# Where a one-core attention and feed-forward kernel starts and ends: fewer groups ahead of the scores, two queues for the first stacks, part of the last product before the last sums

### Which function is being tuned?

```python
xn = layernorm(x)                                   # per token, no weights
q  = einsum('bnhd,hed->bnhe', xn.reshape(B,N,16,16), Wq)   # queries = keys = values
s  = softmax(einsum('bnhe,bmhe->bhnm', q, q) / 16**-0.5) @ q
s  = s.reshape(B,N,256) @ Wp.T + bp
h  = square(relu(xn @ W_fc.T))                      # 1024 values
y  = h @ W_proj.T
g  = silu(spike_count(y) / 5)                       # five steps of a thresholded leaky sum
out = x + s * g
```

### Which lines change?

Batch 0: FC0 to FC3 are computed ahead, FC4 to FC7 become pieces in turns 0 to 5, and Y0 and Y1 stand in turns 4 to 13 (they stood in turns 0 to 10). FC0 to FC7 of batch 0 use other banks. Relus of FC2 to FC7 of batch 0 move from ACT to DVE. Batch 1's x is loaded behind stack group 0 (it stood behind group 3), and its layer norm statistics begin at turn 0.6 (2.0). XT0 and XT1 stand in turns 6 and 7 (8 and 9). Of the first stack's DMAs ACT issues the six q loads of the odd heads, ahead of its first relu. In every batch, the wait for `c_out` stands behind the q loads of a stack group instead of ahead of all, and the two c loads are its last. In batches 0 to 14 `split_sums` and `turn_sums` of pair 1 get the times 25.30 and 25.31. At the end, pair 0 of PROJ2 and PROJ3 (six matmuls each) runs before the last sums, pair 1 (six each) behind them, and the last store is two DMAs of 256 KB. In batch 0 the new turns hold:

```diff
+AHEAD = 4
+def bank_of(kind, k, first):
+    return (k + 2) % 3 if first and kind == FC and k < KF else BANK[kind][k]
 def stretches(first, last):
-    return (0, 0, 12, 29, 40) if first else (0, 9, 18, 27, 36) if last else (0, 9, 20, 30, 40)
+    return (0, 4, 14, 29, 40) if first else (0, 9, 18, 27, 36) if last else (0, 9, 20, 30, 40)
...
     if first:
-        early = [[], []]
-        second = [[(0, Y, 0), (0, Y, 1), (0, FC, 8)], [(0, Y, 1), (0, Y, 0), None]]
+        early = [[(0, FC, k) for k in range(AHEAD, KF)], [None] + [(0, FC, k) for k in range(AHEAD, KF - 1)]]
+        second = [[(0, Y, 0), (0, FC, 8), (0, Y, 1)], [(0, FC, 7), (0, Y, 1), (0, Y, 0)]]
...
-    ahead = [(0, FC, k) for k in range(KF)] if first else []
+    ahead = [(0, FC, k) for k in range(AHEAD)] if first else []
...
+        def stack_parts(odd, at):
+            parts, base = q_scratch.rearrange("(i w) s e n -> w s e i n", w=2)[odd], BASES[odd]
+            return [(stack[base + row:base + row + DH, at, :], parts[part, :, at, :])
+                    for stack, order in ((key_stack, (0, 0, 1)), (query_stack, (0, 1, 0))) for row, part in zip((0, 16, 33), order)]
...
                     wait_apart(sp, s.q_out, b * 64 + 64)
-                    wait_apart(sp, s.c_out, b * 16 + 16)
-                def load_stack(b, g):
+                def load_stack(b, g, odds=(0, 1)):
...
+                        for dst, src in stack_parts(odd, at):
+                            sp.dma_start(dst, src).then_inc(s.stack_in[g], 16)
+                    wait_apart(sp, s.c_out, b * 16 + 16)
+                    for odd, base in enumerate(BASES):
                         sp.dma_start(query_stack[base + 32:base + 33, at, :],
...
-                for g in range(NG):
+                load_stack(0, 0, (0, 1) if exact else (0,))
+                load_x(1)
+                for g in range(1, NG):
                     load_stack(0, g)
...
-                store_out(B - 1, 1)
-                sp.wait_ge(s.out_done, B * 32)
+                for part in range(2):
+                    sp.wait_ge(s.comb_set, (B - 1) * 4 + 3 + part)
+                    sp.dma_start(out_v[B - 1, :, 4 + 2 * part:6 + 2 * part, :], x_out[:, 2 * part:2 * part + 2, :]).then_inc(s.out_done, 16)
+                sp.wait_ge(s.out_done, B * 32 + 16)
...
+                for (kind, k), free in zip(TAIL, ((s.y_set, B * 4), (s.s_set, (B - 1) * 4 + 2))):
+                        pe.wait_ge(*free)
+                        pe.wait_ge(s.res_set, (B - 1) * 8 + 6)
+                        tail_pair(k, 0)
                 sums(B - 1, 2 * STEPS - LAG, 2 * STEPS)
...
-                    whole_group(B - 1, (B - 1) % 2, kind, k, aux[BANK[kind][k]])
+                        pe.wait_ge(s.res_set, B * 8)
+                        tail_pair(k, 1).then_inc(s.pe_done[PROJ], 1)
...
                     nc.scalar.activation(w_p16[:, 0, :, :], fold_bank, ACT.Copy, scale=WS).then_inc(wp_split, 1)
-                    for k in range(KF):
+                    act.wait_ge(s.q_out, 64)
+                    for dst, src in stack_parts(1, slice(0, G // 2)):
+                        act.dma_start(dst, src).then_inc(s.stack_in[0], 16)
+                    for k in range(2):
                         relu_ahead(k)
...
-                        (stats_at, stats_by), (apply_at, apply_by) = ((2.0, 0.4), (5.4, 0.35)) if first else ((4.4, 0.55), (9.3, 0.5))
+                        (stats_at, stats_by), (apply_at, apply_by) = ((0.6, 0.3), (3.0, 0.3)) if first else ((4.4, 0.55), (9.3, 0.5))
...
-                                wait_for = {-1: 1.1, 1: 0.8, 3: 3.4 if not last else 1.0, 5: 2.3}[unit]
+                                wait_for = {-1: 1.1, 1: 0.8, 3: 3.9 if not last else 1.0, 5: 2.3}[unit]
...
-                        tasks.append((5.0 if first else 8.6, inv_std, (b + 1,)))
+                        tasks.append((2.8 if first else 8.6, inv_std, (b + 1,)))
```

More of the change, by code:

```diff
@@ L173, in plan @@
                     at += COLUMNS[kind]
-        opened = {pair[1][0]} if n != 1 or not first else set()
+        opened = {pair[1][0]}
         for at, rows, group, i in sorted(pieces):
@@ L190, in plan @@
         if n == 1:
-            whole = [(XT, k, (8 if first else 11) + k) for k in range(2)]
+            whole = [(XT, k, (6 if first else 11) + k) for k in range(2)]
         if n == 2:
@@ L401, in in_general @@
         def in_general(eng, run):
-            eng.wait_ge(bounded.out_done, B * 32)
+            eng.wait_ge(bounded.out_done, B * 32 + 16)
             eng.wait_ge(flag_set, 1)
@@ L455, in load_stack @@
                             for half in range(NH):
-                                sp.dma_start(q_rows[half][base:base + DH, at, :], rows[:, :, half * HALF:(half + 1) * HALF]) \
+                                sp.dma_start(q_rows[half][BASES[odd]:BASES[odd] + DH, at, :], rows[:, :, half * HALF:(half + 1) * HALF]) \
                                     .then_inc(s.stack_in[g], 16)
                             continue
[L459 to L463, removed]
+                        for dst, src in stack_parts(odd, at):
+                            sp.dma_start(dst, src).then_inc(s.stack_in[g], 16)
+                    if exact:
+                        return
+                    wait_apart(sp, s.c_out, b * 16 + 16)
+                    for odd, base in enumerate(BASES):
                         sp.dma_start(query_stack[base + 32:base + 33, at, :],
@@ L515, in body @@
                         load_checks()
-                    if not last:
+                    if not last and not first:
                         load_x(b + 1)
@@ L724, in bank_free @@
                         offset, kind, k = group
-                        bank = BANK[kind][k]
+                        bank = bank_of(kind, k, first and offset == 0)
                         before, of, which = holder[bank]
@@ L738, in side @@
                             bank_free(piece[:3])
-                        bank = aux[BANK[kind][k]]
+                        bank = aux[bank_of(kind, k, first and offset == 0)]
                         if rows is None:
```

31 lines of the change are left out of this document (20 added, 11 removed).

### What does the profiler show before the change?

How to read it: one execution, slowest core, us unless ns; L and a number is a source line. 1 busy time by engine, 2 the same in 40 slices (tenths; PEclk the granted TensorE clock), 3 DMA queues, 4 the chain that set the end, 5 groups by cost and what they waited for, 6 DMA issues and landing times.

```text
span 2506.2 us, 67856 instructions
## 1 busy us (share of the span) xinstructions
PE 2425.4 (97%) x25532; PEld 1015.3 (41%) x25532; DVE 1529.3 (61%) x2573; ACT 2004.6 (80%) x2129; POOL 729.3 (29%) x681
## 2 busy tenths in 40 slices
PE   5999999999999999999999999999999999999996
PEld 2334344443444434344343444434444344443443
DVE  5456565666656676566765656666566765667664
ACT  3888788787888878788787887878888787887885
POOL 5123221333222333222332223332123332223420
PEclk8999999999999999999999999999999999999999
DMA  4011120211202021030211202112020210302200
GB/s 123 30 49 56 36 86 18 66 40 47 75 18 78 28 61 60 19 103 11 58 55 35 87 19 65 40 48 74 19 78 27 61 61 18 103 10 58 73 18 28
DMA packets 61504, 127.63 MB, mean 51 GB/s; under 512 B 15873, under 2 KB 17154, under 8 KB 58754
## 3 DMA queue, kind: packets, MB, share of 16 engines
q1 hardware_dynamic: 61186, 123.25, 15.9%
HBM read 89.11 MB, written 34.08 MB: 49 GB/s over the span
## 4 chain that ended last, share of the span: by engine, by line
PE 90%; DVE 5%; issue 2%; ACT 2%; POOL 1%; DMA 0%; DVEq 0%; SPq 0%; POOLq 0%; ACTq 0%
PE acc L644 37%; PE scores L671 21%; PE aux L565 14%; PE aux L556 12%; PE aux L571 2%; PE aux L547 2%; ACT e L833 2%; PE aux L613 2%; DVE acc_t L995 1%; DVE q_hi L884 1%; PE aux L625 1%; DVE q_lo L886 1%; DVE r L943 0%; DVE res L1004 0%; DVE acc_t L993 0%
## 5 line engine op out<-in xcount | busy, mean ns | idle before, releaser
L833 ACT ACTIVATE e<-scores 128x1024 f32<-128x1024 f32 x2048 | 1960.8, 1025 | 440.8 <-PE scores L671 435.7
L644 PE MATMUL acc<-e,v_ones 128*32 128x512 f32 (+1 forms) x10240 | 1013.3, 513 | 2.1 <-issue 1.4
L671 PE MATMUL scores<-query_stack,key_stack 49*128 49x512 f16 x4096 | 687.4, 383 | 16.2 <-ACT e L833 10.0
L1209 POOL TENSOR_TENSOR r_squared<-r 128x512 f32<-128x512 f32 x256 | 266.5, 1041 | 967.3 <-DVE r L943 954.1
L644 PEld LDWEIGHTS acc<-e,v_ones 128*32 128x32 f32 x10240 | 267.5, 109 | 449.8 <-issue 369.9
L565 PE MATMUL aux<-w_proj,h_t 64*128 64x256 f16 x6144 | 445.2, 270 | 4.0 <-issue 4.0
L556 PE MATMUL aux<-xn_t,w_fc 64*128 64x512 f16 x2976 | 439.5, 376 | 1.2 <-issue 1.2
L671 PEld LDWEIGHTS scores<-query_stack,key_stack 49*128 49x128 f16 x4096 | 164.2, 93 | 612.9 <-ACT e L833 508.0
L565 PEld LDWEIGHTS aux<-w_proj,h_t 64*128 64x128 f16 x6144 | 335.1, 94 | 107.8 <-issue 5.1
L1212 POOL TENSOR_TENSOR h_t<-r_squared,h_t 128x512 f16<-128x512 f32 x256 | 309.9, 1211 | 39.5 <-POOL r_squared L1209 3.6
L974 DVE STREAM_TRANSPOSE acc_t<-acc 128x512 f32<-128x512 f32 x128 | 91.4, 714 | 276.9 <-PE acc L644 276.6
(11 more groups left out here) (74 smaller groups left out, 1028.0 us busy)
## 6 DMA issues: line engine op xcount, KB each, us to landing
key_stack<-q_scratch SPq DMA_DIRECT2D x384, 64.0 KB
query_stack<-q_scratch SPq DMA_DIRECT2D x384, 64.0 KB
x_tok<-x SPq DMA_DIRECT2D x16, 1024.0 KB, 5.0
x_out<-x SPq DMA_DIRECT2D x32, 512.0 KB, 4.0
out<-x_out SPq DMA_DIRECT2D x32, 512.0 KB, 2.7
q_scratch<-q_hi SPq DMA_DIRECT2D x32, 256.0 KB
q_scratch<-q_lo SPq DMA_DIRECT2D x32, 256.0 KB
query_stack<-c_scratch SPq DMA_DIRECT2D x128, 4.0 KB
```

The lines of the kernel that those rows point to most:

```text
L644: ins = nc.tensor.matmul(acc[STRIP * n:STRIP * (n + 1), cols], v_ones[:, j, G * g + n, :], e[:, tile, n % 2, cols], start=j == 0 and low = ...
L671: return nc.tensor.matmul(bank, key_stack[base:base + 49, at, j * P:(j + 1) * P], query_stack[base:base + 49, at, half * HALF:(half + 1) * ...
L833: nc.scalar.activation(e[:, tile % NE, :, :], scores[tile % 2][:, :, :], ACT.Exp, scale=4.0 if exact else SCORE_SCALE).then_inc(s.exp_done, 1)
L1209: nc.gpsimd.tensor_tensor(r_squared[:, :], tile, tile, ALU.mult).then_inc(s.rsq_set, 1)
```

### How long did it take before?

| | |
|---|---|
| median of the runs | 2507.78 us |
| profiled execution, own time | 2508.03 us |
| its span (first to last instruction) | 2506.2 us |
| mean granted PE clock | 0.993 |
| ACT busy, DVE busy, POOL busy | 2004.6, 1529.3, 729.3 us |

### What happened to the run time?

The edit saved 0.97% of the run time.

The kernel after takes 2483.40 us (median of four runs, 2482.68 to 2485.55), the kernel before 2508.28 beside it (2506.93 to 2509.22). The ratio is 0.9903, with a 95% interval of 0.9887 to 0.9919: faster by about 25 us. The forecast was 2480.3 us, in a range of 2475.5 to 2491.

The account below looks back on a forecast made before the run. TensorE, busy for 97% of the span, was taken as the bound. From 2508.03 us, 14.8 (split), 12.1 (start) and 0.6 (end) came off: 2480.5, as a median 2480.3 us; range 2475.5 to 2491.

Parts of the forecast that it names:

- the ports: Batch 0: ln_apply on VectorE holds back GpSimd's squares through shared ports; one 2.1 us stretch makes the start worth 1.1 less.
- The split: All batches but the last: TensorE's q_lo wait of 1.05 us goes, times 14, 14.8 us saved; bounds 12 and 15.
- the loop's wait moves: Loop batches: Q3 starts in time but FC14 or the acc transpose is 0.8 late a batch, 2491.5 us; chance 0.11.
- the slower case: Loop batches: the split blocks VectorE so TensorE waits over 2.0 us for Q3's bank; 2522 at 3 us; chance 0.05.
- The start: Batch 0: first scores at 42.0, first sums at 47.7, worth 12.1 us after later costs; bounds 5 and 15.
- the turns behind: Batch 0, turns 2 to 28: 101.95 us before, dearer by 0.9 through moved FC pieces.
- GpSimd's chain: Batch 0: relus 4 to 7 with GpSimd's squares may delay Y0; 1.3 us allowed (0 to 5).
- such waits: Batch 0: a TensorE wait for h_t or q_lo inside turns 4 to 6 would show the prediction wrong.
- the head gives back half: Batch 0: TensorE at half clock in turns 0 to 4, or Y0 held; 7 us lost, 2487.5 us; chance 0.17.
- The stack over two queues: Start: group 0's stack lands by about 41, covered, or up to 1.5 late if the queues don't add up.
- The end: Last batch: early matmuls cost 1.3, smaller late product returns 1.3, smaller last store saves 0.65; −0.6 in all.

Follow-up runs that it names:

- experiment 1: Kernel before with only the split of pair 1 moved from 24.80 to 25.30: 2495.21 us, ratio 0.9950 to the kernel before.
- experiment 4: Kernel after with all twelve q loads of the first stack issued by SyncE, none by ScalarE: 2487.80 us, ratio 0.9918 to the kernel before.
- experiment 8: Kernel before, eight groups still ahead, with only the first stack's load edits (second queue, batch 1's x, c_out wait): 2514.20 us, ratio 1.0024.
- Experiment 5: Kernel after with the early halves of PROJ2 and PROJ3 moved into turns 38 and 39 of the last batch: 2481.67 us, ratio 0.9895 to before.

### Why was the prediction right, and where it missed?

The total came out 3.1 us above the forecast. Of that, 2.1 stand in the profiled executions (25.4 us of span won, 27.5 forecast); the other 1.0 is how far these lie from their medians, which no term was meant to cover. Inside the 2.1 three things offset one another: the start and the loop's 13 batches gave 0.5 and 0.7 more than written, and the place where the loop ends gave 2.8 less, a loss that was not in the sum. So part of the closeness of the total is luck; what each edit does was foreseen, apart from the stack, the ports and the loop's exit below.

- **The split.** Forecast −14.8 (14 times 1.05). Measured over 13 batches: 1.10 a batch in the full change, 1.14 alone (experiment 1). No wait took its place at Q3, FC14 or C0: the rival "the loop's wait moves" is out, and so is the slower case, which needed 2 us a batch at Q3, where there is now none. What I did not see is that in batch 0 the same edit meets PROJ0, which costs 2.6 us unless the new plan moves it; in the full change the plan did.
- **The start.** Forecast −12.1, measured −12.58. First scores 42.0, measured 42.25, behind fold_range as said; first sums 47.7, measured 47.75; the turns behind 102.9 plus 1.3 for GpSimd's chain, measured 103.53. The two new waits for h_t in batch 0 (at 61.56 and 65.38 us) take 1.4 us in all, about that allowance: such waits were named as a sign of error, and came at the size that the sum had for them. The turns themselves cost some 0.25 instead of 0.9. The clock stayed at 1.00 from 42.25 on, so the rival "the head gives back half" is out. A square of GpSimd took 2.90 us beside VectorE's split of w_proj, against 1.04 alone. By the rule of the Trainium skill cited in the prediction (SBUF — State Buffer, "SBUF: two separate sides") such a stretch is one engine held back while the other has the shared ports, and this trace agrees. But the prediction had the wrong engine held back where it mattered. Beside the eight ln_apply GpSimd's squares took 1.04 us and its subtracts 1.15 to 1.16, as ever, and it was ln_apply on VectorE that stretched:

```profile
L906 DVE TENSOR_SCALAR x_tok<-x_tok,mean_var,rstd x8: 401/513/1381, 55.4 to 61.9; 128x256 f32<-128x256 f32 x8
```
```profile
L871 DVE TENSOR_SCALAR x_tok<-x_tok,mean_var,rstd x8: 404/406/415, 74.7 to 80.4; 128x256 f32<-128x256 f32 x8
```

(Shortest, median and longest in ns, after and before.) Four of the eight took 0.62, 1.12, 1.38 and 1.38 us, 2.9 us more in all than at 0.40. Two relus on VectorE, at 58.41 and 62.22, start right behind four ln_apply each, GpSimd's square follows each of them, and the h_t that TensorE waits for is the end of that chain. So the chain was held back, by way of VectorE: the two h_t are done at 61.50 and 65.31 us, where the prediction had 59.3 and 63.5.
- **The stack over two queues.** I took it as covered with up to 1.5 us at stake. It was worth 4.0 (experiment 4), of which 1.3 is the wait and 2.7 is put down to the clock behind it. And it is worth that only with four groups ahead. With eight the edits of the stack's loads make the kernel slower (experiment 8): the first scores come 2.6 us later, since the six issues stand ahead of ScalarE's relus, but only 0.5 of it is left at turn 29, and most of the loss lies in region 15, with ScalarE's stop. The term did not enter the sum, so the total did not suffer; its price without cover was underestimated.
- **The end.** Forecast −0.6, measured −0.52, but not by the parts as written. The early halves cost 1.41 and not 1.3; the late product took less for them, most of it at full clock; the store gave 0 to 0.7.
- **The step that is missing**: what happens where the loop ends. The prediction treats the batches 1 to 14 as alike, has no term for leaving them, and takes the waits of TensorE in 400 to 2300 us; the stop is at 2337, outside that stretch, and was there before (1.25 us). In all ten kernels profiled with four groups ahead it stands at the ninth of 16 sums and takes 2.57 to 3.14 us; in the four with eight ahead it is 19 matmuls later and takes 0.99 to 1.26. VectorE has its own some 15 us on (2.7 to 3.4 and 1.6 to 1.7, in all but experiment 8), ScalarE in two kernels (3.83 and 1.34). With the clock behind them region 15 lost 1.3 us in the change, where the wait removed there and the new end should have won 1.65.

**What stays open.** That these stops are waits for code is not shown by taking the cause away, but the traces hold more than the "issue" label. They have the packets that fetch instructions: 16 KB each on queue q8, 215 or 216 in a run, and 8 KB each on q14. DMA traffic in 2305 to 2307.1 us, just ahead of TensorE's restart at 2308.47 in the kernel after:

```profile
q8 instruction: 1, 0.02, 2.9%
```

In all fourteen traces TensorE runs on 1.36 to 1.53 us after a q8 packet has ended. In the ten kernels with four groups ahead this packet starts only 0.1 to 0.7 us after TensorE has stopped; in the four with eight ahead it starts 1.35 to 1.39 us before. That is the difference between the long stops and the short ones. VectorE's thirteen stops end 1.34 to 1.57 us behind a packet of q14, ScalarE's two 1.37 and 1.10. So the stops very probably are waits for code; why the fetch starts later with four groups ahead, which is what lengthened the stop in the change, stays open.

A page of the Trainium skill bears on it (Runtime: NRT & Kernel Launch, "Instruction fetch mechanics"): code is fetched ahead in blocks of 256 instructions, in order, and a jump out of what is held makes the engine wait for a fetch. The kind of stop agrees. As to the place, TensorE's stops stand 8 matmuls (four groups ahead) and 27 (eight) behind the point at which the loop jumped back six times before, at 0.2 to 0.3 us each. If the blocks counted from the start of the program and the 128 empty instructions lay in it, they would have moved the stop by half a block, and it did not move by one matmul; how the blocks lie in these programs, and which step out of the loop is such a jump, is unknown.

Nor does a count of ScalarE's instructions explain its stop simply. It stopped for 3.83 us in experiment 8, with six DMA issues more than before, and for 1.34 us in experiment 4, with six relus fewer and no issues; with both edits, as in the kernel after, it has no such stop. A rival that I didn't test is that the engines' stops lengthen one another when they leave the loop closer together.

**The faster version.** Experiment 5 has the lowest median: with its variants of 16 and 32 empty instructions it took 2481.67, 2482.57 and 2482.11 us, the kernel after with 0, 64 and 128 took 2483.40, 2485.39 and 2482.73. The means differ by 1.7 us (2482.12 against 2483.84), of the size of the 1.4 expected, but each pair's intervals overlap, so that it is faster than the kernel after is not shown.

### What carries over to other kernels?

Look for the bubble before placing extra work: the same 12 matmuls cost 1.4 us behind the last scores and nothing in a turn in which TensorE waits for ScalarE. Price a second DMA queue by what its engine has queued behind the issues: the same six issues saved 4.0 us in one schedule and, with the edits that go with them, cost 2.6 us at the first scores in another. Read the trace where a loop ends as a stage of its own, and test the parts of a change alone: here the parts' savings (12.5, 6.6, 0.3) add up to 19.4 of the 24.9 us. Of the missing 5.5 us, 3.6 are the wait that the split alone causes in batch 0, with the clock behind it, and that the head's plan takes away; most of the rest is what the head alone loses behind the loop, for a reason that stays open.

### What did the hardware show that I had not expected?

- A wait of 3.6 us at the start came with another 2.7 us behind it, where the granted clock fell: 0.68 and 0.81 of full speed in the 20 us behind it, 1.00 where the wait was 1.04 us.
- Engines stop behind the exit of a loop for 1.0 to 3.8 us with no releaser (TensorE in all fourteen traces), and run on 1.10 to 1.57 us after a packet that fetches instructions has ended. Changes at the start of ScalarE's program came with a stop of 3.83 us there 2300 us later.
- Where VectorE's ln_apply and GpSimd's square and subtract ran side by side, it was VectorE that was held: 0.62 to 1.38 us for four instructions that take 0.40 alone, while GpSimd kept its 1.04 and 1.16.
- Equal code in the last region gave 1.06 or 1.93 us for the same eight matmuls behind the stop, and the runs of one kernel lie 1.5 to 6.6 us apart: smaller differences than that are read here only from medians of several kernels with the same edit, or from one place in the traces.
